# A graph network's segment sum with the one-hots as TensorE's held operand, in four column groups, and a fold

## The diff under test

For a gathered group the operands change places: the one-hot of a tile (32 columns) is held and the tile's messages (128 columns) are moved through, and tile t writes the output partitions 32t to 32t+31 of one 128x128 block of PSUM, without accumulation over the tiles. ScalarE copies this block to SBUF (`agg_parts`) at the end of its slot. In the next slot, behind the first product, TensorE multiplies the copy (held) by `fold`, four stacked 32x32 identities, which adds the four parts and gives the same transposed 128x32 window as before; VectorE adds that to `aggT`. Permuted groups stay as they were, and so does VectorE's work. `agg_parts` shares its memory with the matrix of the layer norm, which is therefore set later.

```diff
@@ -130,9 +130,9 @@
         hT = sb("hT", [P, NP])
         aggT = sb("aggT", [P, AGG])
 
-        ident_lane = sb("ident_lane", [P, P + 1])
-        ident, lane = ident_lane[:, 0:P], ident_lane[:, P:P + 1]
-        mean_mat = sb("mean_mat", [P, P])
+        ident_lane = sb("ident_lane", [P, P + 1 + WIN])
+        ident, lane, fold = ident_lane[:, 0:P], ident_lane[:, P:P + 1], ident_lane[:, P + 1:P + 1 + WIN]
+        mean_mat = agg_parts = sb("agg_parts", [P, F])
         ones_row = sb("ones_row", [1, P])
         iota = sb("iota", [P, NB * WIN + 1], i16)
         half_col = sb("half_col", [P, 1])
...
@@ -262,6 +262,7 @@
 
         ps_h, ps_w, (ps_a, ps_g) = (psum(name, 2) for name in ("ps_h", "ps_w", "ps_a"))
         ps_turn = [ps_a, ps_g]
+        ps_part, ps_fold = ps_a[:, 0:F], ps_a[:, F:F + WIN]
         ps_rank = ps_h + ps_w + ps_turn
         ps_pair = ctx.enter_context(nc.psum_tensor("ps_pair", [P, 1024], f32))
         ps_t = [ps_pair[:, 0:512], ps_pair[:, 512:1024]]
...
@@ -294,6 +295,8 @@
         exp_done = slot_sems("exp_")
         hot_equal, hot_done = sem("hot_equal"), sem("hot_done")
         select_done, picked_done = sem("select_done"), sem("picked_done")
+        mean_set = sem("mean_set")
+        part_done, part_kept = sem("part_done"), sem("part_kept")
         part_added = slot_sems("part_added", TPG - 1)
         slices_set, win_set, count_slices = sem("slices_set"), sem("win_set"), sem("count_slices")
         shift_set = sem("shift_set")
...
@@ -365,6 +368,9 @@
 
             def wait_part(self, t, u):
                 self.eng.wait_ge(part_added[t], self.value(u))
+
+            def wait_gathered(self, sem, u):
+                self.eng.wait_ge(sem, self.reg(J * (M - 1), use_of(u) + 1 + M))
 
             def wait_permuted(self, sem, u):
                 self.eng.wait_ge(sem, self.value(u))
...
@@ -575,6 +581,7 @@
                 pe.sem_inc(s, PRIME)
             for s in tile_counted:
                 pe.sem_inc(s, 1)
+            pe.sem_inc(part_done, M)
 
             def project(d, c, m, copied):
...
@@ -648,9 +655,15 @@
                         mm = pe.matmul(ps_a[:, t * PWIN:(t + 1) * PWIN], msg[:, u % 2, t * F:(t + 1) * F], phot[:, t, :],
                                        start=True, stop=True)
                     else:
-                        mm = pe.matmul(ps_a[:, 0:WIN], msg[:, u % 2, t * F:(t + 1) * F], hot[:, u % M * TPG + t, :],
-                                       start=(t == 0), stop=(t == TPG - 1))
-                mm.then_inc(agg_done[u % M], 1)
+                        mm = pe.matmul(ps_part[t * WIN:(t + 1) * WIN, :], hot[:, u % M * TPG + t, :],
+                                       msg[:, u % 2, t * F:(t + 1) * F], start=True, stop=True)
+                mm.then_inc(agg_done[u % M] if permuted(u) else part_done, 1)
+
+            def fold_parts(uses, u):
+
+                if not permuted(u):
+                    uses.wait_gathered(part_kept, u)
+                    pe.matmul(ps_fold, agg_parts[:, :], fold, start=True, stop=True).then_inc(agg_done[u % M], 1)
 
             def count_tile(uses, q):
...
@@ -727,11 +740,15 @@
                             uses.wait(ssp_done, i - 2)
                             pe.matmul(ps_h[i % 2][:, :], edge_w[0:G1, EW_W1:EW_W1 + F], attr[:, i % AS, :],
                                       start=True, stop=True).then_inc(mm1_done[i % M], 1)
+                            if i >= 5:
+                                fold_parts(uses, i - 5)
+                            else:
+                                with pe.If(it > 0):
+                                    fold_parts(uses, i - 5)
+                                    if i < 2:
+                                        second_product(uses, it, i - 2, layer)
                             if i >= 2:
                                 second_product(uses, it, i - 2, layer)
-                            else:
-                                with pe.If(it > 0):
-                                    second_product(uses, it, i - 2, layer)
                             if i == 3:
                                 with pe.If(load_early(pe, it) > 0):
                                     chunk_project(layer * NCH + load_early(pe, it, 1))
...
@@ -753,10 +770,12 @@
                                 with pe.If(load_early(pe, it) > 0):
                                     chunk_prod2(layer * NCH + load_early(pe, it, 1))
                     uses = Uses(pe, layer * (K * NIT) + k * NIT + (NIT - 1))
-                    for i in range(U, U + 4):
+                    for i in range(U, U + 5):
+                        fold_parts(uses, i - 5)
                         if i - 2 < U:
                             second_product(uses, NIT - 1, i - 2, layer)
-                        aggregate(uses, i - 4)
+                        if i - 4 < U:
+                            aggregate(uses, i - 4)
                 with pe.If(load_early(pe, NIT - 1) > 0):
                     late_chunks(layer, EARLY)
                 with pe.Else():
...
@@ -778,6 +797,7 @@
                         pe.matmul(ps_w[d % 2][:, :], mean_mat[:, :], lg[:, d % 2, :], start=True, stop=True
                                   ).then_inc(ln_var, 1)
 
+            pe.wait_ge(mean_set, 1)
             layer_norm(0)
             def gin_prod1(g, c):
                 pe.wait_ge(z_done, g * NCH + c + 1)
...
@@ -882,6 +902,7 @@
             act.sem_inc(proj_copied, 2)
             for s in exp_done + log_done + seeded + [picked_done]:
                 act.sem_inc(s, PRIME)
+            act.sem_inc(part_kept, M)
 
             def store(rows_of_chunk, c, copies, half):
...
@@ -935,6 +956,11 @@
                 uses.wait_permuted(select_done, v)
                 uses.wait(msg_done, v - M)
                 act.copy(picked, ps_g[:, :]).then_inc(picked_done, 1)
+
+            def keep_parts(uses, v):
+                if not permuted(v):
+                    uses.wait_gathered(part_done, v)
+                    act.copy(agg_parts[:, :], ps_part).then_inc(part_kept, 1)
 
             def seed(uses, v):
                 uses.wait(msg_done, v - 2)
...
@@ -988,9 +1014,17 @@
                                         seed(uses, u - 1)
                                 if u == 1:
                                     seed(uses, u - 1)
+                            if u >= 4:
+                                keep_parts(uses, u - 4)
+                            else:
+                                with act.If(it > 0):
+                                    keep_parts(uses, u - 4)
                     uses = Uses(act, layer * (K * NIT) + k * NIT + (NIT - 1))
                     seed(uses, U - 1)
+                    keep_parts(uses, U - 4)
                     keep_picked(uses, U - 1)
+                    for v in range(U - 3, U - 1):
+                        keep_parts(uses, v)
                 with act.If(load_early(act, NIT - 1) > 0):
                     late_chunks(layer, EARLY, next_half)
                 with act.Else():
...
@@ -1314,7 +1348,7 @@
                     window = aggT[:, bass.ds(start, WIN)]
                     uses.wait(agg_done, u)
                     uses.wait(add_done, u - 1)
-                    dve.tensor_tensor(window, window, ps_a[:, 0:WIN], ALU.add).then_inc(add_done[u % M], 1)
+                    dve.tensor_tensor(window, window, ps_fold, ALU.add).then_inc(add_done[u % M], 1)
 
             def message(uses, turn, it, u):
...
@@ -1652,7 +1686,8 @@
     eps = np.ascontiguousarray(np.broadcast_to(arr(L1_gnn_eps)[:, None, None], (L1, P, 1)))
     gin_w = np.concatenate([arr(L1_gnn_W1), arr(L1_gnn_W2), arr(L1_gnn_b1)[:, :, None],
                             arr(L1_gnn_b2)[:, :, None], eps], axis=2)
-    ident = np.concatenate([np.eye(P, dtype=np.float32), np.arange(P, dtype=np.float32)[:, None]], axis=1)
+    ident = np.concatenate([np.eye(P, dtype=np.float32), np.arange(P, dtype=np.float32)[:, None],
+                            np.tile(np.eye(WIN, dtype=np.float32), (TPG, 1))], axis=1)
     iota = np.ascontiguousarray(np.broadcast_to(np.arange(NB * WIN + 1, dtype=np.int16), (P, NB * WIN + 1)))
 
     nc = bacc.Bacc("TRN2", target_bir_lowering=False, num_devices=1)
```

More of the change, by code:

```diff
@@ L511, in _ @@
             pool.memset(ones_mat[:, :], 1.0).then_inc(consts_set, 1)
-            pool.memset(mean_mat[:, :], 1.0 / F).then_inc(consts_set, 1)
             pool.memset(eps_col[:, :], LN_EPS).then_inc(consts_set, 1)
@@ L555, in _ @@
             most = load_most_edges(pool)
+            pool.memset(mean_mat[:, :], 1.0 / F).then_inc(mean_set, 1)
             with pool.If(most > COUNT_MAX):
@@ L590, in _ @@
             pe.wait_ge(consts_in, 16 * 3)
-            pe.wait_ge(consts_set, 7)
+            pe.wait_ge(consts_set, 6)
             pe.wait_ge(buckets_set, 1)
@@ L908, in _ @@
                 project(0, c, c, 0)
-            act.wait_ge(consts_set, 7)
+            act.wait_ge(consts_set, 6)
             act.wait_ge(length_set, 1)
```

## The program it belongs to

```python
def ssp(x): return jax.nn.softplus(x) - LOG2
# stage 0: N = 2500 nodes, E = 82500 edges, 128 features, 100 edge attributes, 6 layers
C = 0.5 * (jnp.cos(edge_length * PI / CUTOFF) + 1.0)
C = C * (edge_length <= CUTOFF) * (edge_length >= 0.0)
h = z
for l in range(L):
    W = ssp(edge_attr @ mlp_w1[l] + mlp_b1[l]) @ mlp_w2[l] + mlp_b2[l]
    W = W * C[:, None]
    xf = h @ conv_w1[l]
    msg = xf[src] * W
    agg = jax.ops.segment_sum(msg, dst, num_segments=N)
    x2 = agg @ conv_w2[l] + conv_b2[l]
    h = h + (ssp(x2) @ lin_w[l] + lin_b[l])
# stage 1: the same edges, 3 layers
for l in range(3):
    agg = jax.ops.segment_sum(h[src], dst, num_segments=n)
    z = (1.0 + eps[l]) * h + agg
    h = jnp.maximum(z @ W1[l] + b1[l], 0.0) @ W2[l] + b2[l]
# x = layernorm(x + stage 0), then x = layernorm(x + stage 1)
```

## Baseline

| | |
|---|---|
| time, median of 3 runs | 4921.55 us (4910.82 to 4936.08) |
| the profiled execution: its own time, its span | 4932.1 us, 4930.0 us |
| mean granted TensorE clock | 0.904 of full speed |
| busy: TensorE products / weight loads | 4036.9 us (82%) / 3061.9 us (62%) |
| busy: VectorE, ScalarE, GpSimd | 3029.4 (61%), 2184.5 (44%), 3062.1 us (62%) |
| chain of waits that ended last | TensorE 47%, VectorE 19%, issue 12% |

### Its profile

One profiled execution on the slowest core, in us unless ns is written; L12 is line 12 of the kernel. 1 busy time (PEld: TensorE's weight loads), 2 busy tenths in 40 slices (PEclk: granted clock), 3 DMA queues, 4 the chain that ended last, 5 costly groups with the idle time before them and its releaser, 6 DMA issues.

```text
span 4930.0 us, 94220 instructions
## 1 busy us (share of the span) xinstructions
PE 4036.9 (82%) x24550; PEld 3061.9 (62%) x24551; DVE 3029.4 (61%) x8095; ACT 2184.5 (44%) x3585; POOL 3062.1 (62%) x3179
## 2 busy tenths in 40 slices
PE   0068888888888888888888888888888888888898
PEld 0056666666766666666666667667766667666544
DVE  4045666666766667667666666666666667666512
ACT  0024455444554445445544455445444455445312
POOL 4716776747776747777647777477766477767100
PEclk5588999998999989999989999899999899999999
DMA  4165444434444434444444444344444344444100
GB/s 192 43 194 166 121 126 122 123 99 136 125 130 120 121 111 129 126 121 128 120 115 123 125 125 124 95 135 126 125 123 117 110 127 129 121 120 124 44 1 12
DMA packets 341750, 576.14 MB, mean 117 GB/s; under 512 B 95402, under 2 KB 133748, under 8 KB 339764
## 3 DMA queue, kind: packets, MB, share of 16 engines
q1 hardware_dynamic: 218700, 356.85, 23.3%
q0 software_dynamic: 100800, 204.87, 16.1%
q10 hardware_dynamic: 21928, 11.64, 0.8%
HBM read 525.36 MB, written 47.71 MB: 116 GB/s over the span
## 4 chain that ended last, share of the span: by engine, by line
PE 47%; DVE 19%; issue 12%; DVEq 10%; ACT 4%; DMA 4%; POOL 3%; SPq 1%; ACTq 0%; POOLq 0%
PE ps_a L651 11%; PE ps_h L728 11%; PE ps_w L636 8%; PE ps_a L625 7%; DVE aggT L1309 6%; DVEq L324 5%; PE ps_pair L813 4%; POOL permuted L522 3%; DVEq L1312 2%; DVE hid L1476 2%; ACT xc L977 2%; ACT xc L975 2%; DVE phot L1288 2%; DVE hot L1292 2%; PE ps_pair L663 1%
## 5 line engine op out<-in xcount | busy, mean ns | idle before, releaser
L547 POOL DMA_INDIRECT rows<-node_table,src_all x3006 | 2893.8, 963 | 1293.1 <-issue 1144.5
L636 PEld LDWEIGHTS ps_w<-edge_w,hid 128*128 128x128 f32 x8064 | 1093.0, 202 | 425.0 <-issue 424.7
L728 PE MATMUL ps_h<-buffers,edge_w 112*128 112x512 f32 x2016 | 1156.2, 657 | 19.0 <-DVE hid L1476 17.9
L636 PE MATMUL ps_w<-edge_w,hid 128*128 128x128 f32 x8064 | 1129.7, 285 | 28.1 <-ACT ps_w L941 26.4
L651 PE MATMUL ps_a<-hot,ex_msg 128*128 128x32 f32 x6048 | 831.4, 283 | 364.0 <-DVE aggT L1309 357.0
L975 ACT ACTIVATE xc<-ps_h 128x512 f32<-128x512 f32 x1008 | 601.9, 597 | 1186.4 <-PE ps_h L728 1174.7
L1476 DVE SCALAR_TENSOR_TENSOR hid<-xc,ps_h 128x512 f32<-128x512 f32 x1008 | 686.9, 681 | 643.7 <-PE ps_w L636 551.5
L651 PEld LDWEIGHTS ps_a<-hot,ex_msg 128*128 128x128 f32 x6048 | 785.3, 203 | 398.4 <-issue 388.4
L941 ACT COPY ps_w<-seed_rows 128x512 f32<-128x512 f32 x1008 | 592.4, 588 | 687.2 <-DVE ex_msg L1329 683.9
L977 ACT ACTIVATE xc<-xc,half_col 128x512 f32<-128x512 f32 x1008 | 727.6, 722 | 33.1
L1329 DVE TENSOR_TENSOR ex_msg<-ps_w,rows 128x512 f32<-128x512 f32 x756 | 516.7, 684 | 38.2 <-DMA rows<-node_table,src_all 22.7
(11 more groups left out here) (216 smaller groups left out, 2894.0 us busy)
## 6 DMA issues: line engine op xcount, KB each, us to landing
buffers<-in_attr SPq DMA_DIRECT2D x756, 224.0 KB
buffers<-src_select SPq DMA_DIRECT2D x252, 256.0 KB
buffers<-attr_permuted SPq DMA_DIRECT2D x252, 224.0 KB
rows<-node_table,src_all POOLq DMA_INDIRECT x3006
src_select<-ex_msg SPq DMA_DIRECT2D x42, 256.0 KB, 3.3
attr_permuted<-ex_msg SPq DMA_DIRECT2D x42, 224.0 KB, 2.6
permuted<-aggT SPq DMA_DIRECT2D x7, 1248.0 KB, 16.4
hid<-permuted SPq DMA_DIRECT2D x42, 208.0 KB, 3.8
```

The costliest lines, as they stand in the source:

```text
L547: pool.indirect_dma_start(out=rows[:, use % RS, t * F:(t + 1) * F], out_offset=None, in_=table_d[half][:, :], in_offset=bass.IndirectOffse ...
L636: mm = pe.matmul(ps_w[u % 2][:, t * F:(t + 1) * F], hid[:, u % 2, t * P:(t + 1) * P], edge_w[:, EW_W2:EW_W2 + F], start=False, stop=(t == ...
L728: pe.matmul(ps_h[i % 2][:, :], edge_w[0:G1, EW_W1:EW_W1 + F], attr[:, i % AS, :], start=True, stop=True).then_inc(mm1_done[i % M], 1)
```

## Expected

TensorE and GpSimd's gathers were taken to set the edge loop's pace together. The sum was -130 us of TensorE work, +50 of stalls, less some 30 off the path: about -50 us, giving 4870 us, range 4785 to 5010.

## On the chip

New time over old: 1.0806, so slower.

The kernel after takes 5316.94 us (5303.56 to 5335.58), beside 4925.13 us of the kernel before on the same chips. One of the ten runs of the kernel before, at 5023.75 us, is a slow one; by the fast runs the kernel after takes 1.0806 times as long, 95% interval 1.0781 to 1.0831. The profiled executions have spans of 5305.9 and 4930.0 us, 375.9 us apart.

What follows compares the result with a forecast made beforehand.

Steps and rivals of the forecast that it cites:

- 50 us of new stalls: On TensorE: ScalarE's copy behind its PSUM seed and VectorE's addition awaiting the fold would add 50 us of stalls.
- The column groups: TensorE's gathered aggregation: neighbouring tiles overlap, one tile's two instructions don't; five steps of 0.13 us, 0.65 us instead of 1.10.
- The way in which I feared the loss: Column groups run one after another on TensorE: 210 us more before slack, about 5060 us; chance of slower 0.29.
- The fold: On TensorE, adding the four parts takes two more instructions, 0.28 us a group.
- the saving on TensorE's work: Aggregation and fold together save TensorE about 0.17 us a group, 130 us over 756 groups, not all arriving.
- The ceiling by GpSimd: GpSimd's gathers and issue fill 3800 us and wait only 148.6 us for messages, so gains stop near 150 us.
- VectorE's later additions: VectorE's addition, which gates its message, now waits for the fold; counted within the 50 us of new stalls.

## Afterwards

### Why the prediction was wrong

The prediction was 4870 us, about 50 us faster than before; the kernel took 5316.94 us, 8.1% slower, far outside the range of 4785 to 5010 us.

**The main cause** is a step that the sum didn't contain. The fold makes TensorE's queue wait for ScalarE's copy, and behind that wait, in program order, stand the reads of the four table addresses of a permuted group, which its select products (the products that pick its rows from the table) need. Before, the queue issued the first product and read the addresses while the array worked. After, it waited for the copy until that work was nearly over, and then read the addresses with the array idle: idle time before the select products rose from 29.7 to 346.4 us. With these reads moved ahead of the wait in the kernel after, and nothing else changed, the kernel took 4892.8 us, 0.3% less than the 4908.07 us of the kernel before beside it. The reads themselves don't show in the trace; that moving them alone takes the idle time down to 22.1 us shows that they made it (91 us of idle time came up before the fold in return). That one move is worth some 420 us, more than the whole loss. The other way round, the kernel before given only ScalarE's copy and TensorE's wait for it, with no column groups and no fold, took 14.9% longer; with the reads moved ahead of the wait, 2.2%.

**The clock** made it dearer than the idle time. After one such gap, of 1.43 us, the granted clock was 0.50 (1.2 GHz), and a second product took 1.71 us instead of 1.14. Between the kernel after and the one with the reads moved, the same instructions of TensorE took 185 us less busy time beside 324 us less idle time before the select products, and the mean granted clock went from 0.884 to 0.917. The prediction priced no clock at all. No run held the clock while keeping the gaps, so how the loss divides between the two rests on these sums of the traces. Nor is there a fixed ratio: in the kernel before with only the copy and the wait, 314 us more of idle time came with 408 us more of busy time, and why the clock gave up more there stays open.

**"50 us of new stalls"** was the step that failed. It named a right place, that ScalarE's copy stands behind a seed that waits for VectorE, and that VectorE's addition waits for the fold. But it priced only waits for data (82.1 us before the fold's products in the trace after). What the wait does to the queue behind it was put at nothing, and it was 317 us of new idle time before the select products; beside it TensorE's other instructions took 227 us longer. The evidence was in the trace before: select products with dynamic addresses, directly behind the first product, and only 29.7 us of idle time before them.

**The column groups** were sized too cautiously: I expected neighbouring tiles to overlap but the two instructions of one tile not to, five steps of 0.13 us or 0.65 us a group; the trace shows 0.45 us a group on average. The Trainium skill, page "TensorE: Matmul & The Clock Gate", Part 3 (packing small matmuls), says that the array can be addressed in tiles, that several products then run in it at the same time, and that a column tile writes its own 32 output partitions. This trace agrees: 295 ns for one instruction, 337.1 us for all 6048, against 831.4 us before. The weights also became shorter (32 columns, not 128), and no run parts the two. The way in which I feared the loss, column groups that run one after another, did not happen; the loss came although they ran together.

**The fold** was taken at 0.28 us a group and measured 0.38 us (285.4 us over 756). Aggregation and fold together were 0.82 us, against my 0.93, so the saving on TensorE's work was 209 us, not 130.

**The ceiling by GpSimd** held. I read 148.6 us of waits for messages as nearly all that GpSimd could give. With the column groups alone, neither copied nor folded (so the sums are incomplete), TensorE worked 359 us less and the time fell by 142 us, to 4766.54 us; GpSimd's waits for messages went down to 31.8 us. Against that kernel the one with copy, fold and reads in the right order takes 126 us more, which is why even the mended change brings only 0.3%.

**VectorE's later additions** were a real risk, but not the cause here. With the fold put behind the second product, about 1.1 us later, the addition waited 1251.4 us for it in all (424.2 us in the kernel after) and the kernel took 7.3% longer than before, although the clock was at 0.912 and the idle time before the select products down to 152.3 us. With the reads moved instead, this chain stayed as it was and the loss was gone.

### What to carry to other kernels

Before a wait is put into an engine's queue, look at what stands behind it in program order: register loads that read addresses may so far have been hidden under the engine's running work, and a group with dynamic addresses and almost no idle time is a sign of it. Put such reads ahead of the wait. And for TensorE price new gaps twice, as idle time and as the work after them at the lower clock.

### What the runs showed of the hardware

- Eight f32 instructions with 32-column weights into four groups of 32 output partitions took 0.42 us together where the granted clock was 1.00 (kernel after, 2298 us); eight with 128-column weights and 32 moved columns took 1.05 us, also at 1.00 (kernel before, 2013 us). Over the whole execution the means of one are 295 and 283 ns. The loads of the 128x32 weights have a mean of 111 ns, those of the 128x128 weights 203 ns.
- A wait of TensorE's queue that cost 314 us in idle time before the select products cost 408 us more in the busy time of the same instructions (granted clock 0.836 against 0.904). I had not expected the second to be larger than the first. Between the kernel after and the one with the reads moved it was 324 and 185 us.
- With shorter array work ahead of the address reads, more idle time stands behind them without any new wait: 153.0 us of idle time before the select products in the kernel with the column groups alone, 29.7 us before.
